# A mixture of experts in which the weighted sum over the experts is formed by additions of whole rows instead of a strided reduction

**Profile.** The page is one execution under the profiler, slowest core; times in us unless marked ns, Lnnn a source line. Parts: engine busy times, 40 slices in busy tenths (PEclk is TensorE's granted clock), DMA queues, the critical chain, the costliest instruction groups (busy, mean ns, idle before and its releaser), DMA issues. The chain is left out here.

```text
span 2441.4 us, 38225 instructions
## 1 busy us (share of the span) xinstructions
PE 1996.0 (82%) x13180; PEld 1561.6 (64%) x13180; DVE 1398.0 (57%) x3614; ACT 960.0 (39%) x2141; POOL 139.1 (6%) x195
## 2 busy tenths in 40 slices
PE   3588778669967884997999899999799975888775
PEld 2355455358953223997999678787699963555543
DVE  6645455666668997666222256667522247555547
ACT  1345444332223321223444355555344444333344
POOL 1100000110001002000000000000000000000000
PEclk9779788769989995998999999999899987666668
DMA  5000000000000001000000044444100000000000
GB/s 139 31 1 1 1 1 1 31 16 1 0 1 0 1 0 50 1 0 1 1 0 0 20 136 130 129 134 129 32 1 0 0 0 0 1 1 0 0 1 17
DMA packets 47459, 61.63 MB, mean 25 GB/s; under 512 B 7126, under 2 KB 44726, under 8 KB 46744
## 3 DMA queue, kind: packets, MB, share of 16 engines
q1 hardware_dynamic: 47356, 60.31, 8.0%
HBM read 34.08 MB, written 26.21 MB: 25 GB/s over the span
## 5 line engine op out<-in xcount | busy, mean ns | idle before, releaser
L760 ACT ACTIVATE m2a_hid<-psum,m_b 128x256 f32<-128x256 f32 x256 | 100.5, 475 | 114.6 <-PE psum L55 114.5
L760 ACT ACTIVATE m2b_hid<-psum,m_b 128x256 f32<-128x256 f32 x256 | 100.5, 475 | 114.2 <-PE psum L55 114.2
L745 PE MATMUL psum<-m_w,m2a_hid 128*128 128x128 f32 x1024 | 126.2, 277 | 0.0
L745 PE MATMUL psum<-m_w,m2b_hid 128*128 128x128 f32 x1024 | 126.2, 277 | 0.0
L778 DVE SCALAR_TENSOR_TENSOR m2a_acc<-psum,m2a_gates,m2a_acc 128x128 f32<-128x128 f32 x128 | 39.0, 347 | 148.4 <-PE psum L745 148.4
L778 DVE SCALAR_TENSOR_TENSOR m2b_acc<-psum,m2b_gates,m2b_acc 128x128 f32<-128x128 f32 x128 | 39.0, 347 | 148.1 <-PE psum L745 148.1
L745 PEld LDWEIGHTS psum<-m_w,m2a_hid 128*128 128x128 f32 x1024 | 122.1, 194 | 0.6
L745 PEld LDWEIGHTS psum<-m_w,m2b_hid 128*128 128x128 f32 x1024 | 122.1, 194 | 0.6
L2150 ACT ACTIVATE a_p<-a_p,a_nmax 128x256 f32<-128x256 f32 x128 | 64.0, 500 | 143.0 <-DVE a_nmax L2174 143.0
L1881 DVE TENSOR_REDUCE a_nmax<-psum 128x2 f32<-128x512 f32 x128 | 82.9, 687 | 49.5 <-PE psum L1722 49.4
L1115 DVE TENSOR_TENSOR_SCAN a1s_clamped<-a1s_clamp_coef,a1s_bounds 128x1024 f32<-128x1024 f32 x48 | 108.7, 2267 | 0.0
(11 more groups left out here) (625 smaller groups left out, 5509.4 us busy)
## 6 DMA issues: line engine op xcount, KB each, us to landing
a_scratch<-a_pos SPq DMA_DIRECT2D x64, 384.0 KB, 2.7
a_shifted<-a_scratch SPq DMA_DIRECT2D x64, 256.0 KB, 3.1
m_w<-in_m_w SPq DMA_DIRECT2D x1, 2048.0 KB
arena<-in_m_w SPq DMA_DIRECT2D x1, 2048.0 KB, 10.4
arena<-in_m_up SPq DMA_DIRECT2D x1, 1792.0 KB, 7.0
arena<-in_m_pick SPq DMA_DIRECT2D x2, 896.0 KB, 4.5
a_w<-in_a_w SPq DMA_DIRECT2D x1, 1536.0 KB, 7.8
out<-X SPq DMA_DIRECT2D x1, 1024.0 KB, 5.0
```

The lines of the kernel that those rows point to most:

```text
L745: last = nc.tensor.matmul(ps_y(e % 2)[:, t * D:(t + 1) * D], hid[:, e % 2, c * SEQ + t * P:c * SEQ + (t + 1) * P], m.m2_w2[:, e, c, :], st ...
L760: last = nc.scalar.activation(hid[:, e % 2, c * SEQ:(c + 1) * SEQ], ps_up(e % 2)[:, c * SEQ:(c + 1) * SEQ], ACT.Gelu, bias=m.m2_b1[:, e * ...
```

**Old kernel.**

- median of 3 runs: 2432.96 us (2432.85 to 2443.46)
- profiled execution: 2443.27 us
- span of the profiled execution: 2441.4 us
- mean granted TensorE clock over the span: 0.865 of full speed
- busy share of the span: PE 82%, PEld 64%, DVE 57%, ACT 39%, POOL 6%
- units of m3a: first scaling to last addition into X: 1995.85 to 2060.63 us
- units of m3b: first scaling to last addition into X: 2367.35 to 2431.81 us

**Reference program.**

```python
shared_out = _swiglu(fx @ w_shared_in) @ w_shared_out
probs = softmax(fx @ w_gate + gate_bias)
top_val, top_idx = top_k(probs, 2)            # of 8 experts
wdense = zeros((S, 8)).at[arange(S)[:, None], top_idx].add(top_val)
hid = _swiglu(fx @ w1_shared)
for e in range(8):
    routed_out = routed_out + wdense[:, e:e + 1] * (hid @ w2[e])
return shared_out + routed_out
```

**Change tried.** The two tokens are summed together, after the scalings of both. `prod` keeps eight blocks a token and no longer takes a copy of the shared result. A new buffer `sums` holds four blocks a token. VectorE adds blocks 0 to 3 to blocks 4 to 7 for both tokens in one instruction (1024 results per partition) and releases `prod`, adds two blocks to two others in place (512 results), adds the shared result straight out of PSUM (256 results) and releases its bank pair, and adds the last block (256 results). Each addition stands behind a drain. On TensorE the two shared products move behind the expert products of both tokens; they have one semaphore for the pair (`shared_ready`), and they wait once for the addition that read the shared result of the unit before. ScalarE waits for the first addition of the unit before ahead of either token's scalings, where it waited for the same token's reduction.

```diff
--- before.py
+++ after.py
@@ -805,14 +805,15 @@
         silu = sb("silu", [P, 2, 2 * SEQ])
         hid = sb("hid", [P, 2, 2 * SEQ])
         gates = sb("gates", [P, 2, PAIR, 9])
-        prod = sb("prod", [P, PAIR, E + 1, D])
-        acc = sb("acc", [P, PAIR * D])
+        prod = sb("prod", [P, PAIR, E, D])
+        sums = sb("sums", [P, PAIR, E // 2, D])
+        acc = sb("acc", [P, PAIR, D])
         xn = make_norm(nc, ctx, f"{tag}_xn")
-        up_ready, silu_ready, hid_ready, y_ready, shared_used, prod_ready, prod_used = (
-            sem(k) for k in ("up_ready", "silu_ready", "hid_ready", "y_ready", "shared_used", "prod_ready", "prod_used"))
+        up_ready, silu_ready, hid_ready, y_ready, shared_ready, shared_used, prod_ready, prod_used = (
+            sem(k) for k in ("up_ready", "silu_ready", "hid_ready", "y_ready", "shared_ready", "shared_used", "prod_ready", "prod_used"))
         ps_up = m.psum[:, 0:2, :].rearrange("p b f -> p (b f)")
         ps_y = lambda t: m.psum[:, 2 + 2 * t:4 + 2 * t, :].rearrange("p b f -> p (b f)")
-        ps_s = lambda t: m.psum[:, 6 + t, 0:D]
+        ps_s = m.psum[:, 6:8, 0:D]
         block = ctx.enter_context(nc.Block())
 
         @block.tensor
@@ -827,13 +828,15 @@
             def down(u, n):
                 pe.wait_ge(hid_ready, n + 2)
                 for t in range(PAIR):
-                    pe.wait_ge(shared_used, PAIR * n + t + 1)
                     pe.wait_ge(prod_ready, PAIR * n + t + 1)
-                    nc.tensor.matmul(ps_s(t), hid[:, u, SEQ + t * P:SEQ + (t + 1) * P], m.m3_shared_out[:, :], start=True, stop=True)
                     for k in range(2):
                         last = nc.tensor.matmul(ps_y(t)[:, k * 512:(k + 1) * 512], hid[:, u, t * P:(t + 1) * P],
                                                 m.m3_w2[:, k * 512:(k + 1) * 512], start=True, stop=True)
                     last.then_inc(y_ready, 1)
+                pe.wait_ge(shared_used, n + 1)
+                for t in range(PAIR):
+                    last = nc.tensor.matmul(ps_s[:, t, :], hid[:, u, SEQ + t * P:SEQ + (t + 1) * P], m.m3_shared_out[:, :], start=True, stop=True)
+                last.then_inc(shared_ready, 1)
             routing.tensor(pe)
             pipelined(pe, [(0, down), (2, up)])
 
@@ -849,7 +852,7 @@
             def gating(u, n):
                 for t in range(PAIR):
                     act.wait_ge(y_ready, PAIR * n + t + 1)
-                    act.wait_ge(prod_used, PAIR * n + t + 1)
+                    act.wait_ge(prod_used, n + 1)
                     for e in range(E):
                         last = nc.scalar.activation(prod[:, t, e, :], ps_y(t)[:, e * D:(e + 1) * D], ACT.Copy, scale=gates[:, u, t, e:e + 1])
                     last.then_inc(prod_ready, 1)
@@ -858,9 +861,9 @@
         @block.vector
         def _(dve):
             dve.sem_inc(hid_ready, 1)
-            dve.sem_inc(shared_used, PAIR)
+            dve.sem_inc(shared_used, 1)
             dve.sem_inc(prod_ready, PAIR)
-            dve.sem_inc(prod_used, PAIR)
+            dve.sem_inc(prod_used, 1)
 
             def hidden(u, n):
                 nc.vector.tensor_copy(gates[:, u, :, :], gates_of(m, n))
@@ -868,15 +871,17 @@
                 nc.vector.tensor_tensor(hid[:, u, :], silu[:, u, :], ps_up[:, 2 * SEQ:4 * SEQ], ALU.mult).then_inc(hid_ready, 1)
 
             def result_begin(u, n):
-                for t in range(PAIR):
-                    dve.wait_ge(y_ready, PAIR * n + t + 1)
-                    nc.vector.tensor_copy(prod[:, t, E, :], ps_s(t)).then_inc(shared_used, 1)
-                    nc.vector.drain()
-                    dve.wait_ge(prod_ready, PAIR * n + t + 3)
-                    nc.vector.tensor_reduce(acc[:, t * D:(t + 1) * D], prod[:, t, :, :].rearrange("p e d -> p d e"),
-                                            AX.X, ALU.add).then_inc(prod_used, 1)
-                nc.vector.drain()
-                residual_begin(nc, m, xn, n, acc[:, :], 0.5)
+                dve.wait_ge(prod_ready, PAIR * n + PAIR + 2)
+                nc.vector.tensor_tensor(sums[:, :, :, :], prod[:, :, 0:4, :], prod[:, :, 4:8, :], ALU.add).then_inc(prod_used, 1)
+                nc.vector.drain()
+                nc.vector.tensor_tensor(sums[:, :, 0:2, :], sums[:, :, 0:2, :], sums[:, :, 2:4, :], ALU.add)
+                nc.vector.drain()
+                dve.wait_ge(shared_ready, n + 1)
+                nc.vector.tensor_tensor(acc[:, :, :], sums[:, :, 0, :], ps_s, ALU.add).then_inc(shared_used, 1)
+                nc.vector.drain()
+                nc.vector.tensor_tensor(acc[:, :, :], acc[:, :, :], sums[:, :, 1, :], ALU.add)
+                nc.vector.drain()
+                residual_begin(nc, m, xn, n, acc[:, :, :].rearrange("p t d -> p (t d)"), 0.5)
 
             def result_end(u, n):
                 residual_end(nc, dve, m, xn, n)
```

**Outcome.** Faster: a run takes 0.79% less time than it did.

The changed kernel takes 2421.41 us in the median of five runs (2415.07 to 2427.3), the kernel before 2441.01 us in five (2432.85 to 2446.22): a ratio of 0.9921, with a 95% interval of 0.990 to 0.9942. In a second set (six runs of the changed kernel, eleven of the kernel before) the ratio was 0.9926 (0.9905 to 0.9947). So the change takes 0.7 to 0.8% off, 16 to 20 us. The profiled execution of the changed kernel took 2424.68 us (span 2422.9), 18.6 us less than that of the kernel before.

The account below looks back on a forecast made before the run. VectorE bounds the kernel at 8.27 us a unit; at 6.24 a two-unit loop of 13.78 us takes over. Saving 9.9 us in m3b and about 10 in m3a, 20 off 2432.96, gives 2413 us; range 2404 to 2427.

Parts of the forecast that it names:

- The price of the additions: VectorE's four additions in each unit: 1.22, 0.69, 0.425 and 0.43 us, with gaps 3.27 us to L145, before 5.30.
- VectorE's own step: VectorE's own work in one unit of m3a or m3b (a pair of token tiles) falls from 8.27 to 6.24 us.
- The two-unit loop: Hidden product, `up`, first product, scalings, first addition two units on: 13.78 us for two units, 6.89 each, becomes the bound.
- Rival (a): Only VectorE binds in both stages: every unit 6.24 us, 28 us saved in all, 2405 us; chance 14%.
- The shared products' wait: On TensorE, the shared products' wait for the third addition of the unit before costs nothing; otherwise the loop grows one for one.
- The walk through m3b: First additions followed unit by unit through m3b: last L145 at 2421.9 in place of 2431.81, 9.9 us saved.
- Rival (b): TensorE's `up` at the slow clock, 1.7 us more per two units each; all slow: 10 us saved, 2423; chance 20%.
- Rival (c): TensorE stays at the slow clock through most of both stages: a unit 11.1 us, 2467 us in all; chance 6%.

Follow-up runs that it names:

- second profile: The changed kernel profiled once more, with nothing else changed; ratio to the kernel before 0.9926 (0.9905 to 0.9947).
- the kernel with the loop opened: The changed kernel with VectorE's hidden product moved up behind the third addition, the unit before's XN behind it: 2411.66 us, ratio 0.9883 to the kernel before.

**Why the prediction was right, point by point.**

**The price of the additions** held to the hundredth: 1.22, 0.69, 0.42 and 0.42 us, and 3.18 to 3.31 us to L145 for 3.27 in the units of the loop but for one in each stage, where it was 3.37 and 3.57 with more "issue" on the way.

**VectorE's own step**, 6.24 us, is the short step of m3a: 6.22 and 6.23 us behind the first (6.34). In m3b the short steps behind the first are 6.40 and 6.44 us, because there they end with the scalings, as shown above.

**The two-unit loop**, 13.78 us, measured 13.75 to 13.94 us in the second profile's m3a and 13.8 to 14.2 in m3b. That it binds, and not VectorE, is shown by the additions outside it (one) and inside it (two) and by the kernel with the loop opened. Rival (a), 2405 us, did not come about; its step needs another order on VectorE.

**The shared products' wait** cost nothing: TensorE waits for the third addition only with the shared products of the last unit (0.54 us in m3b), behind which no `up` stands. Put back in front it costs more than the change gains. The prediction had the sentence ("it would go into the loop one for one"); the expectation above counted that loop at full clock.

**The walk through m3b** gave 9.9 us for the stage. From the first hidden product to the last L145 it went from 71.64 us (2360.17 to 2431.81) to 62.11 us (2351.17 to 2413.28), 9.5 us less. The start was guessed 0.2 us earlier; relative to the first hidden product the first scalings come 0.08 us earlier in m3b (7.10 for 7.18 us) and 0.38 in m3a (6.27 for 6.65).

**Rival (b)**, the slow clock in the loop, came about once, in m3a:

```profile
2017.33 2.58 PE L824 MATMUL psum<-arena,m_up 128*128 x8 [1.87 <-DVE m3a_hid L871]
2019.70 4.74 PE L833 MATMUL psum<-m_w,m3a_hid 128*128 128x512 f32 x8
```

```profile
2027.14 1.23 DVE L875 TENSOR_TENSOR m3a_sums<-m3a_prod 128x1024 f32<-128x1024 f32 x1 [3.10 <-ACT m3a_prod L857]
```

`up` took 2.58 us and the products of both tokens 4.74 us (3.60 at full clock), behind 1.87 us without work; VectorE then waited 3.10 us, and the step was 9.33 us in place of 7.61. The 1.7 us that it cost is what the prediction set down for one slow `up`, but it lies in two places: 0.59 us in `up` and 1.14 in the products, 1.73 together. The slow pairs of the kernel with two more additions have the same sum otherwise divided (1.37 and 0.36, 0.88 and 0.85, 1.19 and 0.54, 0.78 and 0.95). Of the ten `up` that the prediction counts in the kernel before, three had waited under 1 us; of the seven others four were slow. In the second profile no `up` in the loop of m3a is slow, and its six steps take 41.52 us. So m3a saved 8.5 us in the first profile (71.43 to 62.94 us), 10.3 in the second, and 8.5 + 9.5 = 18.0 of the 18.6 us between the profiled executions lie in the two stages.

**The time itself**, 2413, was missed by 8 us within the range (2404 to 2427). What was off is the base: I took 20 us off 2432.96, the median of three runs, and with two more runs that median became 2441.01. The other base that the prediction names, the profiled execution, gave 2423, and it took 2424.68. The difference, 20 us, was measured as 19.6 and, in the second set, as 16.2; that the first comes so near is in part luck. For the same reason the time alone would speak for rival (b), whose 2423 lies nearer to 2421.41 than 2413 does; only the steps tell that one `up` of ten was slow, and not all.

**Rival (c)** did not come about: the granted clock was 0.93 and 0.98 of full speed in the windows above.

**What to carry to other kernels.**

When an engine that is full gets less to do, follow the waits around the other engines over as many units as the pipeline is deep; here a loop over two units took the place after a quarter of VectorE's unit was gone, and moving one product earlier on the same engine gave over half as much again as the change. A result that frees a buffer late belongs behind the work that doesn't need it, on the engine that waits: the same joined additions lost 1.6% with the shared product in front. A reduction whose inputs lie far apart can be repaired on either side, by adding whole rows or by writing the inputs next to each other; the second took an edit of four lines and left every wait as it was.

**What the runs showed of the hardware beyond that.**

Where the hidden product stands early, POOL's inverse root (128x2) runs beside the first addition, and then takes 1.67 us in place of 0.69:

```profile
2369.99 1.67 POOL L140 TENSOR_TENSOR m3b_xn_inv<-m3b_xn_var,neg_half 128x2 f32<-128x2 f32 x1 [5.52 <-DVE m3b_xn_var L121]
2375.88 0.69 POOL L140 TENSOR_TENSOR m3b_xn_inv<-m3b_xn_var,neg_half 128x2 f32<-128x2 f32 x1 [4.22 <-DVE m3b_xn_var L121]
```

The first of these began 0.10 us after the addition at 2369.89 and ended 0.55 us after it; the addition kept its 1.22 us. In m3b four began behind the addition in this way, and they took 1.60 to 1.72 us. The second began 0.19 us before the addition at 2376.07, which then started with 0.27 us of "issue" ahead of it. The Trainium skill ("SBUF — State Buffer", section "Who interferes with whom") says that an instruction of VectorE with two inputs in SBUF and one of POOL that reads SBUF exclude each other, and that the first to be issued goes on; the trace agrees where the addition began first. Where POOL began first, the two overlap on record by 0.50 us and neither is longer, so it agrees only if POOL had read its inputs by then, which no row shows. The longer POOL instruction cost nothing here, as it ends (2371.66) ahead of the hidden product and XN stands behind that; the step with the late start is 6.18 us, where the others in the loop are 5.94 to 5.97, but that POOL caused it is not shown.

An independent addition of 0.42 us without a drain behind it delayed the hidden product by 0.23 us only. And the time without work ahead of `up` does not by itself tell its clock: 1.99 us behind 2.50 us without work and 2.58 behind 1.87 in one stage of the changed kernel, 3.18 behind 3.61, and 2.77 as well as 1.99 behind 3.43, in the one with two more additions.
